# Order of work on VectorE and GpSimd in a fused attention and mixture-of-experts layer: scales, maxima, input halves and routing portions moved

## The diff under test

In the attention groups VectorE does the scales of units 1 and 2 ahead of the statistics of the group after next, and the maxima of the scores between the low halves of units 1 and 2 instead of behind both. GpSimd makes the low half of the next group's input before it scales weight unit 0 instead of after. At the beginning of the shared expert, the root and the first choice of the first half of the images move ahead of the last magnitudes and the first input's low half. All later routing portions move up by about three thirds, and the portion of a third may now also run in the first six thirds, ahead of the early return. The ranks go to steps 0 and 6 instead of 1 and 7.

```diff
-    RANK_STEPS = (1, 7)
+    RANK_STEPS = (0, 6)
...
-                for k in set_at(g):
-                    unit_scaled(k)
                 if g + 1 < NG:
                     x_lo(g + 1)
                 for k in set_at(g):
+                    unit_scaled(k)
                     unit_lo(k)
...
             for g in range(NG + 2):
                 if g + 1 < NG:
                     xn_group(g + 1)
+                for u in unit_at(g - 1, 1) + unit_at(g - 1, 2):
+                    scales(u, 1)
                 if g + 2 < NG:
                     group_stats(g + 2, mv1, mv1_ready)
...
-                for u in unit_at(g - 1, 1) + unit_at(g - 1, 2):
-                    scales(u, 1)
...
                 for k in set_at(g - 1):
                     unit_lo(3 * k + 1)
-                    unit_lo(3 * k + 2)
                 if g < NG:
                     dve.wait_ge(s_full, g + 1)
                     dve.tensor_reduce(negmax[0:T, :], banks[0:T, 4, 0:G * T].rearrange("p (s k) -> p s k", s=G),
                                       axis=AX.X, op=ALU.max, negate=True).then_inc(max_ready, 1)
+                for k in set_at(g - 1):
+                    unit_lo(3 * k + 2)
...
+                if beside:
+                    beside()
                 if type(n) is int and n < by_pool:
                     return
-                if beside:
-                    beside()
...
             root_guess()
-            root_step()
-            dve.wait_ge(tr_free, len(TR))
-            magnitudes(1)
-            xt_low(0)
-            root_step()
-            root_step()
-            third(0, 0)
+            for _ in range(3):
+                root_step()
             dve.wait_ge(gate_in, 48)
             root_end()
             best_at(0)
             best_one(0, first)
-            third(0, 1)
             best_score(0, 0, first)
-            best_at(0)
-            third(0, 2)
-            best_one(0, second)
-            mask()
-            best_score(0, 1, second)
-            third(1, 0)
-            weights(0)
-            third(1, 1)
-            ranks(0)
-            tiles_before(1, 8)
-            third(1, 2)
-            half_end(0)
-            slots_of_experts(region)
-            slots_of_tokens(0, first)
+            dve.wait_ge(tr_free, len(TR))
+            magnitudes(1)
+            xt_low(0)
+
+            def second_and_mask():
+                best_at(0)
+                best_one(0, second)
+                mask()
...
-            third(2, 0, beside=places_of_first)
-            third(2, 1, beside=ratio_of_second)
...
-            third(8, 1, beside=slots_and_places)
...
-            third(9, 2, beside=scales_of_pieces)
...
+            third(0, 0, beside=second_and_mask)
+            third(0, 1, beside=weights_of_first)
+            third(0, 2, beside=ranks_of_first)
+            third(1, 0, beside=ends_of_first)
+            third(1, 1, beside=places_of_first)
+            third(1, 2, beside=ratio_of_second)
...
+            third(7, 1, beside=slots_and_places)
...
+            third(8, 2, beside=scales_of_pieces)
```

More of the change, by code:

```diff
@@ L1664, in _, with weights_of_first, ranks_of_first, ends_of_first @@
             best_one(0, first)
-            third(0, 1)
             best_score(0, 0, first)
-            best_at(0)
-            third(0, 2)
-            best_one(0, second)
-            mask()
-            best_score(0, 1, second)
-            third(1, 0)
-            weights(0)
-            third(1, 1)
-            ranks(0)
-            tiles_before(1, 8)
-            third(1, 2)
-            half_end(0)
-            slots_of_experts(region)
-            slots_of_tokens(0, first)
+            dve.wait_ge(tr_free, len(TR))
[5 more added lines that the diff above has]
+                mask()
+            def weights_of_first():
+                best_score(0, 1, second)
+                weights(0)
+            def ranks_of_first():
+                ranks(0)
+                tiles_before(1, 8)
+            def ends_of_first():
+                half_end(0)
+                slots_of_experts(region)
+                slots_of_tokens(0, first)
             def places_of_first():
@@ L1725, in _ @@
-            third(5, 0, beside=root_end)
-            third(5, 1, beside=lambda: best_at(1))
[L1727 to L1734, removed]
-            third(8, 1, beside=slots_and_places)
@@ L1736, in _ @@
-            third(8, 2, beside=expert_pieces)
-            third(9, 0, beside=expert_starts)
-            third(9, 1, beside=table_rows)
-            third(9, 2, beside=scales_of_pieces)
-            for c in range(10, PA):
+            third(0, 0, beside=second_and_mask)
[4 more added lines that the diff above has]
+            third(1, 2, beside=ratio_of_second)
@@ new lines, in _ @@
+            third(2, 0, beside=lambda: softplus_square(expo))
+            third(2, 1, beside=lambda: softplus_series(6, 4))
+            third(2, 2, beside=lambda: softplus_series(3, 1))
+            third(3, 0, beside=lambda: softplus_sum(1))
+            third(3, 1, beside=guess)
+            third(3, 2, beside=root_step)
+            third(4, 0, beside=root_step)
+            third(4, 1, beside=root_end)
+            third(4, 2, beside=lambda: best_at(1))
+            third(5, 0, beside=lambda: choose(0, first))
@@ new lines, in _ @@
+            third(5, 1, beside=lambda: best_at(1))
+            third(5, 2, beside=lambda: choose(1, second))
+            third(6, 0, beside=scores_and_mask)
+            third(6, 1, beside=lambda: weights(1))
+            third(6, 2, beside=ranks_and_sums)
+            third(7, 0, beside=ends)
+            third(7, 1, beside=slots_and_places)
+            third(7, 2, beside=expert_pieces)
+            third(8, 0, beside=expert_starts)
+            third(8, 1, beside=table_rows)
+            third(8, 2, beside=scales_of_pieces)
@@ L1742, in _ @@
+            for c in range(9, PA):
                 for r in range(ND):
```

## What the kernel has to compute

```python
h = concatenate([tok(x, W_emb, b_emb, pos_embedding, cls_token), txt], axis=1)   # (32, 114, 192)
h = h + attn(layernorm(h))       # qkv of width 192; softmax(q k^T / sqrt(192)) v, per image
flat = layernorm(h).reshape(-1, 192)                                             # 3648 tokens
scores = sqrt(softplus(flat @ gate_w))
_, indices = top_k(scores + gate_bias, 2)
weights = take_along_axis(scores, indices, axis=1); weights /= clip(weights.sum(-1), 1e-6)
# expert: (silu(min(x @ W1, 10)) * clip(x @ W3, -10, 10)) @ W2, W1 and W3 192 x 768, W2 768 x 192
h = h + expert_shared(flat) + sum over the two chosen experts of weight * expert(flat)
```

## Baseline

| what | before |
|---|---|
| median of three runs | 809.49 us (808.79 to 811.68) |
| the profiled execution's own time, and its span | 811.42 us, 809.7 us |
| busy share TensorE, VectorE, ScalarE, GpSimd | 84%, 66%, 49%, 49% |
| attention groups, about 100 to 240 us: TensorE busy of 20 us from 140 to 160 | 15.54 us, granted clock 0.76 |
| the same window: VectorE, ScalarE, GpSimd | 15.65, 14.27, 10.22 us |
| shared expert, 290 to 350 us: TensorE, VectorE busy of 60 us | 55.79, 55.39 us, granted clock 1.00 |
| around the slot table, 411 to 421 us: TensorE busy of 10 us | 0.68 us |

### Profiler output for the unedited kernel

The page is one execution under the profiler, slowest core; times in us unless marked ns, Lnnn a source line. Parts: engine busy times, 40 slices in busy tenths (PEclk is TensorE's granted clock), DMA queues, the critical chain, the costliest instruction groups (busy, mean ns, idle before and its releaser), DMA issues. The chain is left out here.

```text
span 809.7 us, 18175 instructions
## 1 busy us (share of the span) xinstructions
PE 680.4 (84%) x5948; PEld 596.8 (74%) x5949; DVE 534.6 (66%) x1094; ACT 395.9 (49%) x702; POOL 396.0 (49%) x384
## 2 busy tenths in 40 slices
PE   2895567778878899988859999999999999999893
PEld 1783455667766778887848989888888888888672
DVE  2247477777684999997636777766666666666552
ACT  2244677777742344443424555555444545555342
POOL 2014455554430478846854355555555555554523
PEclk9977666778655999999979999999999999999997
DMA  9921445444441023314322122222222222222101
GB/s 223 207 70 39 118 139 155 147 146 153 148 135 53 28 41 39 45 33 47 34 23 53 29 44 42 39 39 44 41 45 42 44 39 40 45 41 47 32 6 12
DMA packets 50356, 55.67 MB, mean 69 GB/s; under 512 B 8428, under 2 KB 43064, under 8 KB 50312
## 3 DMA queue, kind: packets, MB, share of 16 engines
q1 hardware_dynamic: 32055, 38.09, 17.7%
q0 software_dynamic: 18256, 16.99, 14.2%
HBM read 38.63 MB, written 16.15 MB: 68 GB/s over the span
## 5 line engine op out<-in xcount | busy, mean ns | idle before, releaser
L1644 DVE SCALAR_TENSOR_TENSOR arena<-arena,bscale 128x512 f16<-128x512 f32 (+1 forms) x147 | 103.4, 710 | 124.5 <-ACT arena L866 123.8
L1117 PE MATMUL banks<-arena,W 128*128 128x256 f16 (+1 forms) x612 | 164.2, 268 | 17.5 <-DVE arena L1631 6.5
L866 ACT ACTIVATE arena<-arena,bscale 128x512 f16<-128x512 f32 (+1 forms) x153 | 103.9, 687 | 140.0 <-DVE arena L1631 139.9
L630 POOL DMA_INDIRECT out<-arena x64 | 108.2, 1691 | 121.2 <-DMA out<-arena 85.4
L1120 PE MATMUL banks<-arena,W 128*128 128x256 f16 (+1 forms) x612 | 163.8, 268 | 0.1
L1119 PE MATMUL banks<-arena,W 128*128 128x256 f16 (+1 forms) x612 | 163.8, 268 | 0.0
L1118 PE MATMUL banks<-arena,W 128*128 128x256 f16 (+1 forms) x612 | 163.2, 267 | 0.0
L1121 PE MATMUL banks<-arena,W 128*128 128x256 f16 (+1 forms) x612 | 163.1, 267 | 0.0
L855 ACT ACTIVATE arena<-banks,bscale 128x512 f32<-128x512 f32 (+1 forms) x153 | 98.2, 650 | 98.7 <-PE banks L1121 98.7
L1137 PE MATMUL banks<-W,arena 128*128 (+1 forms) x564 | 139.4, 247 | 7.4 <-ACT arena L844 5.6
L1139 PE MATMUL banks<-W,arena 128*128 (+1 forms) x564 | 139.3, 247 | 0.0
(11 more groups left out here) (255 smaller groups left out, 1211.1 us busy)
## 6 DMA issues: line engine op xcount, KB each, us to landing
arena<-in_L_ffn_w SPq DMA_DIRECT2D x16, 384.0 KB, 3.4
arena<-in_L_ffn_w SPq DMA_DIRECT2D x32, 192.0 KB, 3.9
arena<-in_L_ffn_w SPq DMA_DIRECT2D x8, 576.0 KB, 4.9
arena<-xrows SPq DMA_DIRECT2D x15, 256.0 KB, 4.1
W<-in_x SPq DMA_DIRECT2D x6, 576.0 KB, 9.8
out<-arena POOLq DMA_DIRECT2D x14, 192.0 KB
xrows<-arena SPq DMA_DIRECT2D x8, 308.0 KB
h<-in_txt SPq DMA_DIRECT2D x1, 1848.0 KB
```

The lines of the kernel that those rows point to most:

```text
L630: pool.indirect_dma_start(out=acc, out_offset=IO(sidx[:, SUB * q + u:SUB * q + u + 1], 0), in_=ysb[:, q, u, :], in_offset=None, compute_op ...
L866: last = act.activation(cols(hhi[:, r, :]), cols(act_h[:, n_of(c, r) % 2, :]), ACT.Copy, scale=bscale[:, 3, scale_at(c, i, u)])
L1117: pe.matmul(dst, hi, xT[:, q, 0, cols], start=True, stop=False)
L1644: last = dve.scalar_tensor_tensor(cols(hlo[:, r, :]), cols(act_h[:, q, :]), bscale[:, 3, p], cols(hhi[:, r, :]), ALU.mult, ALU.subtract)
```

## Forecast, written ahead of the run

It took the attention groups' loop through scales and staging transfer, and TensorE's wait for the slot table, as what holds the kernel; 10 + 10 + 3 = 23 us less gives 787 us, range 778 to 800.

## On the chip

Change in run time: -1.7%.

| what | before | after |
|---|---|---|
| median (lowest to highest, runs) | 809.14 us (808.57 to 811.68, 4) | 796.13 us (795.19 to 797.22, 4) |
| ratio of the times | | 0.9834, 95% interval 0.9809 to 0.9858 |
| span of the profiled execution | 809.7 us | 794.3 us |
| first matmul of the shared expert | 257.1 us | 249.0 us |
| slots of the second half ready | 357.4 us | 341.2 us |

The profiled execution of before is one of the long ones, so the two spans differ by 15.4 us where the medians differ by 13.0. By the marks the spans divide into three: the attention groups and what lies ahead of the shared expert are 8.1 us shorter, the stretch from its first matmul to the finished table is 7.5 us shorter (164.5 against 157.0), and the routed part is unchanged.

What follows compares the result with a forecast made beforehand.

Steps and rivals of the forecast that it cites:

- Scales of the weight units ahead of the statistics: Attention groups' seam: scales start right after the last norm, about 2 us a group, taken as 1.4 for seven groups: 10 us.
- Maxima and input's low half earlier: Inside each attention group: shorten the path (ScalarE waits 13.4 us for the maximum), but second low half ends 0.6 us later.
- the longer arm: Inside each attention group: the staging transfer, started by the first low half, is longer than the path the moves shorten.
- Root and first choice moved into VectorE's gap: Shared expert's beginning: about 5 us of VectorE work moves into its 6.95 us wait for the last logits, free.
- the slot table comes so early: Shared expert's end: slots three thirds, 11.3 us, earlier; table near 410 us; TensorE's 9.9 us wait gone: 10 us.
- the low clock behind it: Behind the table wait, 421 to 426 us: clock was 0.50; without the wait about 3 us more come back.
- The rival that was named: First thirds: routing work delays TensorE and clamps by 10 us, attention gives nothing, table stays late: 815 us; slower has 0.05.

## Afterwards

### Why the prediction had the direction right and the sum too large

**The main cause.** The forecast was 23 us less, 787 us; the change made the kernel 13.0 us faster (ratio 0.9834), by two parts whose gains add up within their intervals. The attention groups begin the shared expert 8.1 us earlier (249.0 for 257.1 us), because the scales of the weight units no longer stand behind statistics and normalisation; that move alone, in the kernel before, measured a ratio of 0.9883 (0.9847 to 0.9918). The routing portions bring the slot table 7.5 us earlier after that begin (157.0 for 164.5 us); those moves alone measured 0.9904 (0.9867 to 0.994). These 7.5 us are GpSimd's pause in front of the second half's slots, which shrank from 10.72 to 2.82 us, less the 0.3 us by which its first scatter came later.

**Scales of the weight units ahead of the statistics: right in kind, in size partly by luck.** The attention groups were forecast to give 10 us, 1.4 us for each of seven groups. TensorE's wait behind the scales went from 12.7 to 1.4 us, and the three groups between 129 and 190 us shrank from 20.3 to 18.0 us each. The group ahead of them gained 2.0 us, but the first two groups took 2.1 us longer together (38.1 us; with the scales alone 36.0, as before), and the last one did not shrink. So the seven groups gave 6.8 us, by an average of unlike ones. The other 1.4 us of the 8.1, less 0.1 us of a later start, lie behind the last group, where the three edits alone gave nothing (49.0 us, 48.8 before).

**Maxima and input's low half earlier: no gain, as the forecast half said.** It named the transfer into the staging buffers as the longer arm. All three edits in the kernel before measured 0.9904, the scales alone 0.9883: the other two add nothing that can be measured. With the scales moved, the maxima's move took ScalarE's wait for them from 13.4 to 1.1 us and its wait for the transfers from 13.8 to 25.0. The input's low half has a price that was not foreseen. GpSimd stands idle for the input and begins the weight unit behind it: in one group the next unit's transfer started 4.7 us after the group's first product instead of 3.05 with the scales alone. With GpSimd's order put back the kernel took 0.9789 (0.9741 to 0.9836) of its before; that this is better than the full change is likely and not shown.

**Root and first choice moved into VectorE's gap, at no cost: right.** VectorE's idle time of 6.95 us in front of the last magnitudes is gone and nothing came later for it.

**The step that failed: the slot table comes so early that TensorE's wait for it, 10 us, is gone, and the low clock behind it, 3 us more.** Of these 13 us 7.5 came. TensorE still waited 6.0 us, and the 5 us behind the wait still ran at a clock of 0.50. Two things were mis-sized. The slots were to come three thirds of 3.77 us, 11.3 us, earlier; they came 8.1 earlier, as the ranks in the first and seventh steps made TensorE wait 5.9 us for VectorE (3.0 before) and pushed the thirds back. With that wait put off, the slots came another 3.0 us and the table 2.6 us earlier. And the wait was reckoned against TensorE's old arrival; but TensorE, too, came 3.6 us sooner after the begin of the shared expert (151.0 for 154.6 us), and what it gained there it stood waiting for. GpSimd's pause of 10.72 us had held up TensorE as well. Among the scatters stand GpSimd's adds of the shared expert's rows; ScalarE waited 11.1 us in all for them before it could write the next rows, and TensorE waited for ScalarE. In the kernel before:

```profile
PE banks L1137 <- ACT arena L844: 5.6, 5, 2.5
```

In the changed kernel ScalarE waits 0.3 us for these adds, and this wait of TensorE is gone. In every trace with the old order of the routing ScalarE's wait is 11.1 to 12.7 us, in every one with the new order 0.4 at most.

**What the forecast did not look at: GpSimd as the limit.** The first half's slots came earlier, but GpSimd had six low halves to do first, and its first scatter left 33.2 us after the first matmul, against 32.9 before. From there it scattered up to the table with a pause of 2.82 us for the slots and one of 2.95 us that the profile does not explain, so slots that come still earlier can give no more than 2.8 us. Even before, they could give no more than the 10.72 us of that pause. With sixteen of the scatters left out (their pairs then miss in the routed part) the wait was gone, the clock stayed at 1.00, and the kernel took 0.9682 of its before, about 12 us less than the full change. What is left of the wait is therefore mainly the length of the scatters and no longer the lateness of the slots.

**The rival that was named, the new work in the first thirds,** was real in its mechanism (5.9 and 2.0 us of waits for ranks and mask) and small in effect, because in this stretch TensorE only comes earlier to the table for which it waits.

### What to carry to other kernels

When a producer is moved up so that a wait ends sooner, follow every engine between it and the wait: here the slots came 8.1 us sooner, and the engine that scatters them, with one pause of 10.7 us for the slots to fill, set what arrived. Ask also whether that pause holds up the engine that waits: where it does, both sides come earlier and the wait shrinks by the difference only (3.9 us of 7.5 here). A wait that shrinks to nothing can turn into the next wait in the same loop one for one (maxima into transfers, 12.3 us against 11.2), so count a group's gain by the period of its loop and not by the waits. Where several edits come together, time the one on the loop alone: here it gained as much as its three together.

### What the runs showed of the hardware

An operation on VectorE took on average nearly three times as long beside GpSimd's. Groups of the same kind and shape, 114x192, VectorE's normalisation, 70 to 245 us, of the kernel before, of the changed kernel, and of the scales alone (count, busy us, mean ns):

```profile
L1259 DVE TENSOR_SCALAR W<-h,arena 114x192 f32<-114x192 f32 x28 | 19.7, 764 | 0.0
L1259 DVE TENSOR_SCALAR arena<-h,arena 114x192 f32<-114x192 f32 x32 | 9.9, 372 | 4.0 <-POOL arena L568 3.9
```

```profile
L1258 DVE TENSOR_SCALAR W<-h,arena 114x192 f32<-114x192 f32 x28 | 27.6, 1045 | 0.0
L1258 DVE TENSOR_SCALAR arena<-h,arena 114x192 f32<-114x192 f32 x32 | 9.9, 374 | 0.1
```

```profile
L1259 DVE TENSOR_SCALAR W<-h,arena 114x192 f32<-114x192 f32 x28 | 19.7, 764 | 0.0
```

The group that writes `xn` (W) runs beside GpSimd's work on the weight unit, the other beside nothing of GpSimd's but operations of 114x4 elements. With the input's low half ahead, more of GpSimd's work on the unit falls on it, and it grows from 764 to 1045 ns, 7.9 us of VectorE in all; with GpSimd's order put back it took 809 ns. In the four traces with GpSimd's old order the mean is 764 to 849 ns, in the four with the new one 1044 to 1114. Four of these operations in a row took 1.25 us where GpSimd had no work, 2.34 us in the kernel before where 1.4 us of them ran beside its work on the unit, and 3.30 us in the changed kernel where 2.5 us did. The Trainium skill, in "SBUF — State Buffer", section "SBUF: two separate sides", says that VectorE, in operations of a two-port mode or with two inputs from SBUF, and GpSimd share one pair of ports as an exclusive lock, which whoever starts first holds for a whole instruction while the other is blocked. The traces agree as far as they go: the four operations lose most of the time that GpSimd works on the unit beside them, 1.1 of 1.4 us and 2.05 of 2.5 us. In which mode they ran, no row shows.

A scatter of 114 pairs cost GpSimd 1.26 us on average (64 of them, 80.7 us) and 0.30 us to the next one, so that a full table took it from 282 to 403 us, with eleven adds of the shared expert's rows and the two pauses of 2.8 and 3.0 us in between.

After a stop of 6.0 us TensorE's granted clock was 0.50, the lower of its two levels, for the next 5 us, and 0.91 in the 5 us behind; without the stop it stayed at 1.00. The products of scores and values of one attention group took 3.1 us at 1.00 and 6.0 us at 0.50.
